# Row normalisation and a half-precision remainder moved to GpSimd, small loads moved to other stages, the last down products reordered, in a two-layer transformer kernel

## The edit

GpSimd runs `normalise` for tiles 2 to 10 and subtracts for the low part of h; VectorE keeps neither. The inverse maxima get a second buffer and VectorE prepares them two tiles ahead, not one. The biases of attention 0 are loaded in the stage before it, the placing of the w3 maxima and the loads of rows 2 and 3 are started in attention 0's last step, and the four rotary tables of attention 1 are loaded during FFN 0, two of them into the output buffer of attention 1. Behind the rounds, the down products of token tile 2 come after the last gate and up products, and those of token tile 3 are cut in three pieces, each issued ahead of the closing norm's TensorE work of one token tile.

```diff
 # FFN 0, sync queue
-                        w12_in.load(sp, 2)
-                        w12_in.load(sp, 3)
-                        w3_in.place(sp)
                         for i in range(2, HT0):
                             w12_in.place(sp, i)
                             if i + 2 < HT0:
                                 sp.wait_ge(s_vn, 2 * (i + 1))
                                 w12_in.load(sp, i + 2)
+                        for dst, of in tables:
+                            sp.dma_start(dst, of).then_inc(s_rope, 16)
 # FFN 0, GpSimd
-                        for norm in (norm1, norm2):
-                            for m in range(QT):
-                                norm.power(pool, m)
+                        def h_low(i):
+                            pool.wait_ge(s_hhi, i + 1)
+                            pool.tensor_tensor(hT_lo[:, i, :], hb[i % 2], hT_hi[:, i, :], ALU.subtract).then_inc(s_hlo, 1)
+
+                        for m in range(QT):
+                            norm1.power(pool, m)
+                        for i in range(2, HT0):
+                            w12_in.normalise(pool, i, w3_in)
+                            if i >= 3:
+                                h_low(i - 3)
+                        for i in range(HT0 - 3, HT0):
+                            h_low(i)
+                        for m in range(QT):
+                            norm2.power(pool, m)
 # FFN 0, VectorE
+                            wait(dve, s_hlo, i - 1)                    # in product(i)
...
-                                                    w12_in.prepare(dve, i + 1) if i + 1 < HT0 else ())
+                                                    w12_in.prepare(dve, 2) if i == 1 else (),
+                                                    w12_in.prepare(dve, i + 2) if i + 2 < HT0 else ())
...
-                            if older:
-                                h_low(i - 2)
-                            if i + 1 < HT0:
-                                w12_in.normalise(dve, i + 1, w3_in)
                             mask(7)
 # FFN 0, TensorE
-                            if i == HT0:
-                                down(2, range(0, LAST - 1))
                         hidden(LAST, 0, GATE(LAST), s_g)
                         hidden(LAST, 1, UP(LAST), s_u)
-                        down(3, range(0, LAST - 1))
-                        for m in range(QT):
+                        for m in (0, 1):
                             down(m, [LAST - 1])
+                        down(2, range(0, LAST))
...
-                        for m in range(QT):
+                        for m in range(QT - 1):
                             down(m, [LAST])
-                        for m in range(QT):
+                        for m, units in enumerate((range(0, 5), range(5, 10), range(10, HT0))):
+                            down(QT - 1, units)
                             next_input(m)
+                        next_input(QT - 1)
 # stage before attention 0, sync queue, behind the weights
+                    for dst, of in biases:
+                        sp.dma_start(dst, of).then_inc(s_bias, 16)
 # attention 0, side work of the sync queue
+                if s == NG - 1:
+                    self.w3_in.place(sp)
+                    for i in (2, 3):
+                        sp.wait_ge(self.w12_in.s_vn, 2 * (i - 1))
+                        self.w12_in.load(sp, i)
 # attention 0 and 1, sync queue
-                        if bias is not None:
-                            sp.dma_start(bqk_t[:, :], bias[0]).then_inc(s_b, 16)
-                            sp.dma_start(bv_t[:, :, :], bias[1].rearrange("p (j c) -> p j c", j=NKG)).then_inc(s_b, 16)
-                        if rope is not None:
-                            for dst, src in zip((cos_q, sin_q, cos_k, sin_k), rope):
-                                sp.dma_start(dst[:, :], src).then_inc(s_b, 16)
```

More of the change, by code:

```diff
@@ L218, in program @@
         s_ident, s_const, s_mask_ld = sem("s_ident"), sem("s_const"), sem("s_mask_ld")
+        s_bias, s_rope = sem("s_bias"), sem("s_rope")
         def load_constants(sp):
@@ L320, in low, with prep0 @@
                                          op0=ALU.mult, op1=ALU.subtract).then_inc(self.s_lo, 1)
-        def prep0(norm, weights, masks, nf4):
+        def prep0(norm, weights, masks, nf4, biases):
             s_x = [sem(f"x_ld{m}") for m in range(QT)]
@@ L407, in attention @@
                 if rope is not None:
-                    cos_q, sin_q, cos_k, sin_k = [sb(ctx, n_(f"rope{i}"), [P, n]) for i, n in enumerate((TQ, TQ, T, T))]
+                    cos_q, sin_q, cos_k, sin_k = rope
                     qsw, ksw = [sb(ctx, n_(f"qsw{i}"), [P, TQ]) for i in range(2)], sb(ctx, n_("ksw"), [P, T])
                 if bias is not None:
-                    bqk_t = sb(ctx, n_("bqk"), [P, NG + NKG])
-                    bv_t = sb(ctx, n_("bv"), [P, NKG, P])
+                    bqk_t, bv_t = bias
                 X = bank[6:8]
-                (s_init, s_b, s_qp, s_kp, s_vp, s_q32, s_k32, s_qb, s_kb, s_qd, s_kd, s_v, s_sc, s_max,
+                (s_init, s_qp, s_kp, s_vp, s_q32, s_k32, s_qb, s_kb, s_qd, s_kd, s_v, s_sc, s_max,
                  s_mt, s_mc, s_st, s_exp, s_sel, s_av, s_oe, s_tr, s_norm) = [both("a_" + k) for k in (
-                     "init", "b", "qp", "kp", "vp", "q32", "k32", "qb", "kb", "qd", "kd", "v", "sc", "max",
+                     "init", "qp", "kp", "vp", "q32", "k32", "qb", "kb", "qd", "kd", "v", "sc", "max",
                      "mt", "mc", "st", "exp", "sel", "av", "oe", "tr", "norm")]
@@ L581, in _ @@
                         if bias is not None:
-                            act.wait_ge(s_b, 32)
+                            act.wait_ge(s_bias, 32)
                         def evac(use, dst, s_in, s_out, row, n):
@@ L664, in _ @@
                     def _(dve):
-                        dve.wait_ge(s_b, 32 if rope is None else 64)
+                        if bias is not None:
+                            dve.wait_ge(s_bias, 32)
+                        if rope is not None:
+                            dve.wait_ge(s_rope, 64)
                         def maxes(g, hh, t):
@@ L1022, in __init__ @@
                 self.s_ld = [sem(f"nf_ld{i}") for i in range(n)]
-                self.am, self.ra12 = sb(ctx, "nf_am12", [P, 2, D // BS]), sb(ctx, "nf_ra12", [P, 2 * D // BS])
+                self.am, self.ra12 = sb(ctx, "nf_am12", [P, 2, D // BS]), [sb(ctx, f"nf_ra12_{i}", [P, 2 * D // BS]) for i in range(2)]
                 self.am12o = [sb(ctx, f"nf_am12o_{i}", [P, 2, D // BS]) for i in range(2)]
@@ L1049, in prepare @@
             def prepare(self, dve, i):
-                ra12 = self.ra12
+                ra12 = self.ra12[i % 2]
                 flat = self.am[:, :, :].rearrange("p j b -> p (j b)")
@@ L1059, in prepare @@
                 link.ready()
-                wait(dve, self.s_vn, 2 * i)
+                wait(dve, self.s_vn, 2 * (i - 1))
                 link(dve.scalar_tensor_tensor(out=ra12[:, :], in0=flat, scalar=0.0, in1=flat,
@@ L1108, in normalise @@
                 e.tensor_tensor(self.blocks(vn[:, 0:2 * D]), self.blocks(self.raw[i % len(self.raw)][:, :]),
-                                self.ra12[:, :].unsqueeze(2).to_broadcast([P, 2 * D // BS, BS]), ALU.mult).then_inc(self.s_vn, 1)
+                                self.ra12[i % 2][:, :].unsqueeze(2).to_broadcast([P, 2 * D // BS, BS]), ALU.mult).then_inc(self.s_vn, 1)
                 inverse = w3_in.ra3[:, :, i * (P // G32):(i + 1) * (P // G32)].unsqueeze(3).to_broadcast([P, 4, P // G32, G32])
@@ L1191, in accumulate, with ffn0 @@
                 prod.then_inc(used, 1)
-        def ffn0(w3_in, w12_in, code, xT1, xq, w1_parts):
+        def ffn0(w3_in, w12_in, code, xT1, xq, w1_parts, tables):
             am12o, am3o, qscale, qinv, vn = w12_in.am12o, w3_in.am3o, w12_in.qscale, w12_in.qinv, w12_in.vn
@@ L1309, in product @@
                             dve.wait_ge(s_u, i + 1)
+                            wait(dve, s_hlo, i - 1)
                             dve.scalar_tensor_tensor(out=hb[i % 2], in0=UP(i)[:, :], scalar=qinv[:, i:i + 1], in1=sg[i % 2],
                                                      op0=ALU.mult, op1=ALU.mult).then_inc(s_h, 1)
-                        def h_low(i):
-                            dve.wait_ge(s_hhi, i + 1)
-                            dve.tensor_tensor(hT_lo[:, i, :], hb[i % 2], hT_hi[:, i, :], ALU.subtract).then_inc(s_hlo, 1)
                         dve.tensor_tensor(xres[:, :, (NG - 1) * P:], xres[:, :, (NG - 1) * P:], ao0[:, :, (NG - 1) * P:], ALU.add).then_inc(s_x1, 1)
@@ L2070, in program @@
         wqkv1_parts = [w[:, :, 0:WQKV1] for w in wqkv]
+        rope_t = [sb(top, f"rope{i}", [P, TOWN])[:, :] for i in range(2)] + [ao1[:, i, :] for i in range(2)]
         with ExitStack() as c_nf4:
@@ L2074, in program @@
             with ExitStack() as c0:
+                bqk_t, bv_t = sb(c0, "bqk", [P, NG + NKG0]), sb(c0, "bv", [P, NKG0, P])
```

(9 more changed lines are left out.)

## The computation

```python
x = L0_attn_x                                              # (4, 512, 512) float32
x = x + L0_attn(layernorm(x), Wq, bq, Wk, bk, Wv, bv)      # 32 query heads of 16, 16 key heads
x = x + L0_ffn(layernorm(x), w1, w2, w3)                   # hidden width 1376
x = x + L1_attn(layernorm(x), Wq, Wk, Wv, Wo)              # rotary positions, 8 key heads
x = x + L1_ffn(layernorm(x), w1, w1_scale, w3, w3_scale, w2, w2_scale)

def nf4_quant_dequant(w):                  # blocks of 64 along the rows
    absmax = max(abs(block))
    idx = searchsorted(bounds, block / absmax)      # 15 bounds, 16 values
    return NF4_CODE[idx] * absmax

def L0_ffn(x, w1, w2, w3):
    dq1, dq2, dq3 = nf4_quant_dequant(w1), ...(w2), ...(w3)
    h = silu(x @ dq1.T) * (x @ dq2.T)
    return h @ dq3.T
```

## The kernel as it stood

| | us |
|---|---|
| time, median of 3 (594.03 to 595.27) | 594.95 |
| span of the profiled execution, slowest core (core 1) | 592.9 |
| spans of the eight cores | 577.3 to 592.9 |
| PE / DVE / ACT / POOL busy over the span | 462.5 / 409.3 / 281.8 / 123.6 |
| 240 to 280 (middle of FFN 0): PE / DVE / ACT / POOL busy of 40.0 | 37.05 / 34.42 / 29.80 / 0.00 |
| 330 to 360 (end of the rounds): PE / DVE busy of 30.0 | 29.42 / 13.34 |
| 380 to 420 (end of FFN 0, start of attention 1): PE / DVE busy of 40.0, granted clock | 22.73 / 17.82, 0.72 |
| VectorE's wait for the w3 maxima's transfer in the first round of FFN 0, ending at 167.43 | 1.45 |
| FFN 0's last VectorE instruction of the closing norm ends; attention 1's first matmul starts | 391.3; 396.06 |

### Profiler output for the unedited kernel

One profiled execution on the slowest core, in us unless ns is written; L12 is line 12 of the kernel. 1 busy time (PEld: TensorE's weight loads), 2 busy tenths in 40 slices (PEclk: granted clock), 3 DMA queues, 4 the chain that ended last, 5 costly groups with the idle time before them and its releaser, 6 DMA issues. The chain is left out here.

```text
span 592.9 us, 11256 instructions; the slowest of 8 cores (577.3 to 592.9 us)
## 1 busy us (share of the span) xinstructions
PE 462.5 (78%) x4604; PEld 228.6 (39%) x4604; DVE 409.3 (69%) x738; ACT 281.8 (48%) x361; POOL 123.6 (21%) x168
## 2 busy tenths in 40 slices
PE   2488577779358899999999999663638978589997
PEld 1153222323134444444444444333324544235444
DVE  6218688977568988888998831824877885356455
ACT  3125354644339777777878721314646556021110
POOL 3601222665300000000000000135098713000000
PEclk9979577979769999999999999958757567768899
DMA  8932100000311110111100010027464420000000
GB/s 224 269 61 78 32 2 2 3 3 2 74 4 38 37 35 6 37 36 38 38 2 3 1 54 28 27 52 223 124 202 145 140 75 3 1 0 1 1 18 18
DMA packets 29155, 31.70 MB, mean 53 GB/s; under 512 B 12848, under 2 KB 18608, under 8 KB 28848
## 3 DMA queue, kind: packets, MB, share of 16 engines
q1 hardware_dynamic: 28096, 30.30, 18.5%
q10 hardware_dynamic: 1008, 0.69, 0.6%
HBM read 26.63 MB, written 0.52 MB: 46 GB/s over the span
## 5 line engine op out<-in xcount | busy, mean ns | idle before, releaser
L1161 ACT ACTIVATE nf_sign<-nf_vn,nf_offset 128x1536 f16<-128x1536 f32 x70 | 107.2, 1571 | 2.1 <-PEq L507 2.0
L651 ACT ACTIVATE a_PT<-score 128x1024 f32<-128x1024 f32 (+2 forms) x80 | 64.7, 811 | 77.1 <-PE score L840 48.9
L674 DVE TENSOR_REDUCE a_Mx<-score 128x2 f32<-128x256 f32 (+2 forms) x96 | 79.5, 859 | 22.2 <-PE score L812 21.8
L1151 DVE TENSOR_SCALAR nf_over<-nf_vn 128x1536 f16<-128x1536 f32 x80 | 75.8, 948 | 0.0
L840 PE MATMUL score<-a_Qst,a_Kst 50*128 50x128 f16 (+5 forms) x256 | 34.9, 316 | 41.1 <-DMA a_Qst<-a_msp 19.8
L278 POOL TENSOR_TENSOR f_n_rstd<-f_n_ve,mhalf 128x1 f32<-128x1 f32 x8 | 5.1, 640 | 229.8 <-DVE f_n_ve L273 229.8
L1184 PE MATMUL score<-nf_over,nf_diag 64*64 64x512 f16 x320 | 32.1, 392 | 26.5 <-DVE nf_dq L1289 12.9
L1184 PE MATMUL score<-nf_sign,nf_diag 64*64 64x512 f16 x480 | 45.3, 390 | 0.0
L826 PE MATMUL score<-a_Kst,a_Qst 48*128 48x128 f16 (+2 forms) x192 | 34.9, 370 | 12.6 <-DMA a_Qst<-a_qs 8.6
L856 PE MATMUL turn<-a_PT,a_V 128*32 128x128 f32 (+5 forms) x512 | 43.3, 455 | 1.2 <-DVE a_msp L684 1.1
L1880 PE MATMUL score<-dq_unit,f_xt_hi 128*128 128x512 f16 (+1 forms) x128 | 39.5, 400 | 1.5 <-DVE f_xt_lo L1812 1.5
(11 more groups left out here) (229 smaller groups left out, 1079.0 us busy)
## 6 DMA issues: line engine op xcount, KB each, us to landing
nf_raw<-in_w SPq DMA_DIRECT2D x22, 256.0 KB, 4.0
dq_unit<-in_w SPq DMA_DIRECT2D x5, 1024.0 KB, 7.5
nf_w<-in_w SPq DMA_DIRECT2D x1, 2816.0 KB, 19.4
w_raw<-in_wqkv SPq DMA_DIRECT2D x4, 512.0 KB, 11.0
xres<-in_w SPq DMA_DIRECT2D x2, 1024.0 KB, 5.6
ao<-in_w SPq DMA_DIRECT2D x2, 1024.0 KB, 6.8
nf_vn<-in_wqkv SPq DMA_DIRECT2D x4, 384.0 KB, 3.9
a_Qst<-a_qs SPq DMA_DIRECT2D x21, 64.0 KB, 2.5
```

What stands on the lines that cost most here:

```text
L651: act.activation(PT[hh][:, :, chunk_at[c]:chunk_at[c] + chunk_n[c]], score[pair_of["T", s, hh, c]][:, :, 0:chunk_n[c]], ACT.Exp, scale=sca ...
L674: dve.tensor_reduce(Mx[:, u, :, e, qt], score[pair_of["S", g, hh, t]][:, :, s_at[qt]:s_at[qt] + KEYS * (qt + 1)], AX.X, ALU.max).then_inc( ...
L1151: dve.tensor_scalar(over[place % len(over)], unit.vn[i % 2][:, :], NF4_BOUNDS[k], first, ALU.is_le if k < ZERO else ALU.is_gt, ALU.mult).t ...
L1161: act.activation(signs[made % len(signs)], unit.vn[i % 2][:, :], ACT.Sign, scale=SIGN_LINES[n][0], bias=self.offset[:, n:n + 1]).then_inc( ...
```

## Measured

The kernel after takes 570.88 us, median of 4 runs (562.21 to 572.46), against 595.07 us of the kernel before in the same comparison: 24.2 us less.

What follows compares the result with a forecast made beforehand. TensorE is busiest in FFN 0's rounds, 37.05 of 40.0 us, and waits for VectorE. Four successive stretches add up: 10 + 6.5 + 1.4 + 1 + 5 - 1 = 22.9 us less, so 572 us, between 564 and 584.

Steps and rivals of the forecast that it cites:

- The rounds: FFN 0, nine rounds: most of TensorE's 13.6 us of waits for VectorE end; 10 us taken as gained.
- How much VectorE is relieved: FFN 0 rounds: normalising, about 1.8 us, and the low part of h, 0.6, take 2.4 us out of VectorE's 17.5.
- the route by which the kernel could have become slower: FFN 0: GpSimd's reads double all eight 0.95 us compares, a round costs 5.2 us more, time 629 us; chance of slower 0.04.
- GpSimd's pace: FFN 0 rounds: GpSimd needs twice as long as VectorE for the moved work, but has most of a round for it.
- The first rounds: FFN 0's first round: VectorE stalls there, preparing two tiles; plus 1 us.
- The start of attention 0: TensorE no longer stands until ScalarE has the biases, minus 5.5 us, and about 1 for a higher clock: 6.5.
- The term for the clock: Start of attention 0: matmuls that then run at a higher clock give about 1 us.
- The w3 maxima: Loading them earlier gives 1.4 us.
- The rotary tables: Attention 1: VectorE waits for the table until 401.69, its input comes hardly a microsecond earlier; minus 1 us.
- The end of FFN 0: 30 down products leave the path to the first token tile; closing norm begins 6.5 us sooner, 5 kept after delayed transposes.

## Looking back

### Why the prediction was right

The forecast was 572 us and the time is 570.88. The main cause of the 24 us, 10.5 of them: in FFN 0 TensorE no longer waits for VectorE, because normalising and the low part of h left VectorE's fixed order. The round went from 17.5 to 16.2 us, and with those two put back on VectorE it was 17.5 again and the stage 12.4 us longer. That is more than the 9.8 us net by which the change shortened these rounds, as the first two rounds, in which VectorE still prepared two tiles ahead, were then 3 us longer than in the kernel before. The other parts are the biases (8.0 us, and 7.0 when their loads alone were put back), the order of the last down products (4.9, and 4.2 when put back) and the early placing of the w3 maxima with the loads of rows 2 and 3 (1.6, and 2.3 when put back).

- **The rounds, forecast minus 10.** Right, and for the reason given, that TensorE waited for VectorE's order: 10.5 us less in the eight rounds from tile 3 on. TensorE's busy share in seven of them rose from 93% to 99%, so at most 1 us of their 113.2 is left to be had from VectorE. Put back one at a time, normalising made the round 17.2 us and the low part of h 16.4, so most of it is normalising.
- **How much VectorE is relieved.** The forecast took 2.4 us out of its round; the operations were 2.56 us (1.21 + 0.68 + 0.67), but its busy time on core 4 fell from 15.5 to 13.9 us only, 1.7 less. The rest went into compares that begin during GpSimd's work, 1.2 us instead of 0.95. TensorE no longer waits for a compare, so it costs little; that it costs nothing is not shown. This was the route by which the kernel could have become slower, with all eight compares at twice their time; about three of eight took a quarter longer. The Trainium skill, "SBUF — State Buffer", section "Who interferes with whom", says that VectorE in a two-port mode and GpSimd exclude each other for a whole instruction, whichever issues first. The trace agrees: a compare that begins while GpSimd is busy ends 0.82 us after GpSimd does, and GpSimd's 1.05 us product takes 1.76 when a compare was ahead of it. No row names the mode in which a compare runs.
- **GpSimd's pace.** Forecast at twice VectorE's; measured 1.90 us for the first product against 1.21 and 1.17 for the subtraction against 0.67, 4.8 us of a round of 16.2 in all. The Trainium skill, "GPSIMD Engine Reference", section "Elementwise — side-by-side cycle accounting", has an elementwise sum of two inputs 1.96 times slower there at 2048 elements; here it is 1.6 times at 1024 and 1.7 at 512.
- **The first rounds, forecast plus 1.** Measured plus 0.7, and plus 1.8 on two of the eight cores. VectorE prepares two tiles in the first round and stands 0.8 us for a transfer in it; how the time parts between these is not shown.
- **The start of attention 0, forecast minus 6.5.** Measured minus 8.0. That TensorE stands for ScalarE, and ScalarE for the biases, was right. The gap of 5.5 us was that of one core; the median is 5.1, and the values start 4.6 us sooner (31.8 to 27.2). The term for the clock, 1 us with no row behind its size, was too small: in the kernel before, TensorE started its products at half the rate for 2.7 to 5.5 us behind that gap, and from the first product of the values to the first scores took 12.3 us, now 10.5, so 1.8. A term of 1.5 us was missing: the time between the first scores and FFN 0 fell from 111.4 to 109.9. With the biases put back it was 111.3, so it goes with them, though two cores of the kernel after took 111.2 and 111.3 as well; what makes it was not taken apart.
- **The w3 maxima, forecast minus 1.4.** Measured minus 1.6 up to the first NF4 sum; with the maxima and rows 2 and 3 loaded late again these 1.6 us came back.
- **The rotary tables, forecast minus 1.** This step missed: nothing came. It was read on one core, where VectorE did wait for the table, about 1 us beyond ScalarE's copy. That core is an exception: its granted clock was 0.77 from the stage's first matmul to VectorE's start, and ScalarE's copy of the keys ended 4.7 us after that matmul, on most cores 5.9. On core 4, at 0.50, the copy ended at 401.73 and VectorE started at 401.8, so there was no wait beyond it, and so on five others; TensorE's projection and ScalarE's copy of it set that start. With the tables loaded late again, six of eight cores started 6.0 us after the first matmul against 5.9, and the median of the first scores came no later.
- **The end of FFN 0, forecast minus 6.5 and 5 kept.** Measured 6.5 us earlier at the first residual add, 1.6 given back behind it, where the pieces stand between the token tiles, and 4.9 kept; undoing the order alone cost 4.2.

The terms missed by 1.5 us too little at the start and 1 too much at the tables, and otherwise by half a microsecond or less, and partly cancelled. The stages up to attention 1's first matmul account for 24.3 us, the time for 24.2; that the two agree this closely, and that the median falls within 1.2 us of the forecast, is partly luck, as FFN 1 moves by 8 us between executions. The profiled run, at 562.21 us, lies below the forecast range of 564 to 584.

### What to carry to other kernels

An engine that is busy 89% of a loop can still be what the busiest engine waits for, when its order is fixed: look at what stands between the two instructions that the other one needs, and give that to an idle engine, even one 1.7 times slower, if its result is wanted a whole round later. Here, two small loads behind large ones in one queue cost the wait, 4.6 us, and then another 1.8 in which TensorE started at half clock. Before a load that a wait names is moved, look on several cores at when the other operand was ready.

### What the runs showed of the hardware that was not expected

- A wait at the start of attention 0, 5.1 us as the median of the cores, cost 8.0 (7.0 when put back). Before the gap TensorE's granted clock was at its full 2.4 GHz (1.00 from 20 to 27 us on core 1), and it came back at 1.2 GHz: 0.81 as the mean from 32 to 45 us, against 1.00 from 27 to 38 in the kernel after, where the same products follow without a gap. On core 4 with the biases put back, where the gap was 3.45 us, the first products started at the full rate, 0.11 us apart for half a microsecond, and the sixteen behind them at half, 0.21 us apart.
- VectorE and GpSimd do not slow each other evenly: an instruction loses where it begins while the other engine is at one, and then about up to that one's end. GpSimd's product of 512 columns took 1.05 or 1.76 us, VectorE's compare 0.95 or 1.2, and VectorE's product of two operands from SBUF 1.21 or 1.48 beside GpSimd's subtraction. Not every one loses: VectorE's scaling of TensorE's sums, begun during GpSimd's work, kept its 0.68 and 1.23 us.
- With 2 us of slack in a round of 16.4, the subtraction of 0.67 us put back on VectorE alone still made the round 0.2 us longer.
